# The scatter walk's one-hots of the lane rows, made on ACT instead of VectorE

### What does this kernel compute?

```python
x = _layernorm(x + _L0_gnn_ref(x, edge_index, edge_weight, 12500), axis=-1)
x = _layernorm(x + _L1_gnn_ref(x, edge_index, L1_gnn_W1, L1_gnn_b1, L1_gnn_W2, L1_gnn_b2), axis=-1)
x = _layernorm(x + _L2_gnn_ref(x, edge_attr_64, L2_gnn_W, ..., src, dst), axis=-1)
x = _layernorm(x + _L3_gnn_ref(x, edge_weight, L3_gnn_beta, L3_gnn_eps, edge_index), axis=-1)

# in _L3_gnn_ref: row = src, col = dst
xn = x / jnp.maximum(jnp.linalg.norm(x, axis=-1, keepdims=True), EPS_NORM)
ex = jnp.exp(alpha - amax[row_f])
denom = jax.ops.segment_sum(ex, row_f, num_segments=N)
a = ex / (denom[row_f] + EPS_SOFTMAX)
out = jax.ops.segment_sum(a[:, None] * xn[col_f], row_f, num_segments=N)
return (1.0 + eps[0]) * xn + out
```

### Which lines change?

The comparison that makes the one-hots of the lane rows leaves VectorE. ACT makes them in two instructions over 128x512 elements: the square of the lane row less the partition's own number, and then relu(1 - square), in place. A new semaphore stands between the two. In ACT's program the one-hots of group g come ahead of the rows and indices of group g-1. The wait for the loaded chunk moves to ACT as well. A column of negated partition numbers is made once at the start.

```diff
--- before.py
+++ after.py
@@ -161,6 +161,7 @@
         b2_sb = sb("b2_sb", [P, F])
         bn_sb = sb("bn_sb", [P, 6, F])
         pars = sb("pars", [P, 8])
+        minus_lane = sb("minus_lane", [P, 1])
         block_tmp = sb("block_tmp", [P, BODY])
         picked = sb("picked", [P, 2 * GROUP])
         mask = sb("mask", [P, 1])
@@ -247,6 +248,7 @@
         s.pair_in, s.pair_turned, s.pair_copied, s.pair_mm, s.pair_out = (
             sem(f"pair_{what}") for what in ("in", "turned", "copied", "mm", "out"))
         s.prepared = sem("prepared")
+        s.squared = sem("squared")
         s.lanes_x_in = sem("lanes_x_in")
         s.head_onehots = sem("head_onehots")
         s.head_matmuls = sem("head_matmuls")
@@ -349,6 +351,7 @@
                     dve.wait_ge(s.pool, n.pool)
                     run(nc.vector.tensor_scalar(ident[:, :], lanes_free[:, :], lane_id[:, 0:1], None, ALU.is_equal))
                     run(nc.vector.tensor_scalar(earlier[:, :], lanes_free[:, :], lane_id[:, 0:1], None, ALU.is_lt))
+                    run(nc.vector.tensor_scalar(minus_lane[:, :], lane_id[:, :], -1.0, None, ALU.mult))
                     dve.wait_ge(s.loaded, n.loaded)
 
                     run(nc.vector.tensor_scalar(pars[:, 5:6], pars[:, 0:1], -1.0, None, ALU.mult))
@@ -1406,17 +1409,7 @@
                     make_bins(slice(0, GROUP), 0)
                     with dve.Fori(0, ITS) as i:
                         for g in range(groups):
-                            k, half, slot = g * GROUP, g // 2 % 2, g % 2
-                            if slot == 0:
-                                dve.wait_ge(s.lane_loaded[half], i * 32 + (32 * ITS + 16 * (k // RING + 1)
-                                                                          + (16 if half == 0 else 0)))
-
-                            dve.wait_ge(s.spread, i * BODY + (k + GROUP))
-                            nc.vector.tensor_scalar(
-                                onehot2[:, slot * GROUP:(slot + 1) * GROUP, :].rearrange("p s e -> p (s e)"),
-                                bcast2[:, half, slot * GROUP * P:(slot + 1) * GROUP * P], lane_id[:, 0:1], None,
-                                ALU.is_equal).then_inc(s.lane_onehots, 1)
-
+                            k, slot = g * GROUP, g % 2
                             dve.wait_ge(s.bins_counted, i * (2 * groups) + (S // GROUP + 3 + 2 * g + 2))
                             dve.wait_ge(s.counts_read, i * (3 * groups) + (3 * g + 3))
                             nc.vector.tensor_tensor(places, hist[:, 0:KINDS * BINS], bin_starts,
@@ -1466,21 +1459,40 @@
 
                 @block.scalar
                 def _(act):
+                    def rows_out(i, g):
+
+                        k, slot = g * GROUP, g % 2
+                        act.wait_ge(s.spread, i * BODY + (3 * GROUP + k))
+                        act.wait_ge(s.rows_out[g % 4], i * (2 * 16 * GROUP) + (16 * GROUP * (k // RING) + 16))
+                        for j in range(GROUP):
+                            nc.scalar.activation(rows[:, (k + j) % RING, 0:FX], sums[:, slot * GROUP + j, 0:FX],
+                                                 ACT.Copy, scale=scratch[:, bass.ds(i * BODY + (k + j), 1)])
+                        nc.scalar.activation(
+                            rows[:, k % RING:k % RING + GROUP, FX:ROW].rearrange("p s o -> p (s o)"),
+                            src_col[:, bass.ds(i * BODY + k, GROUP)], ACT.Copy)
+                        act.wait_ge(s.placed, i * groups + (2 + g + 1))
+                        nc.scalar.activation(idx[:, k:k + GROUP], picked[:, slot * GROUP:(slot + 1) * GROUP],
+                                             ACT.Copy).then_inc(s.rows_ready, 1)
+
                     act.sem_inc(s.rows_ready, 2)
+                    act.sem_inc(s.squared, 1)
                     with act.Fori(0, ITS) as i:
                         for g in range(groups):
-                            k, slot = g * GROUP, g % 2
-                            act.wait_ge(s.spread, i * BODY + (3 * GROUP + k))
-                            act.wait_ge(s.rows_out[g % 4], i * (2 * 16 * GROUP) + (16 * GROUP * (k // RING) + 16))
-                            for j in range(GROUP):
-                                nc.scalar.activation(rows[:, (k + j) % RING, 0:FX], sums[:, slot * GROUP + j, 0:FX],
-                                                     ACT.Copy, scale=scratch[:, bass.ds(i * BODY + (k + j), 1)])
-                            nc.scalar.activation(
-                                rows[:, k % RING:k % RING + GROUP, FX:ROW].rearrange("p s o -> p (s o)"),
-                                src_col[:, bass.ds(i * BODY + k, GROUP)], ACT.Copy)
-                            act.wait_ge(s.placed, i * groups + (2 + g + 1))
-                            nc.scalar.activation(idx[:, k:k + GROUP], picked[:, slot * GROUP:(slot + 1) * GROUP],
-                                                 ACT.Copy).then_inc(s.rows_ready, 1)
+                            k, half, slot = g * GROUP, g // 2 % 2, g % 2
+                            if slot == 0:
+                                act.wait_ge(s.lane_loaded[half], i * 32 + (32 * ITS + 16 * (k // RING + 1)
+                                                                          + (16 if half == 0 else 0)))
+                            hot = onehot2[:, slot * GROUP:(slot + 1) * GROUP, :].rearrange("p s e -> p (s e)")
+                            act.wait_ge(s.spread, i * BODY + (k + GROUP))
+                            nc.scalar.activation(hot, bcast2[:, half, slot * GROUP * P:(slot + 1) * GROUP * P],
+                                                 ACT.Square, bias=minus_lane[:, 0:1]).then_inc(s.squared, 1)
+                            act.wait_ge(s.squared, i * groups + (g + 2))
+                            nc.scalar.activation(hot, hot, ACT.Relu, bias=ones[:, 0:1],
+                                                 scale=-1.0).then_inc(s.lane_onehots, 1)
+                            if g == 0:
+                                continue
+                            rows_out(i, g - 1)
+                        rows_out(i, groups - 1)
 
                 @block.sync
                 def _(sp):
```

### What does the profiler show before the change?

The page is one execution under the profiler, slowest core; times in us unless marked ns, Lnnn a source line. Parts: engine busy times, 40 slices in busy tenths (PEclk is TensorE's granted clock), DMA queues, the critical chain, the costliest instruction groups (busy, mean ns, idle before and its releaser), DMA issues. The chain is left out here.

```text
span 23530.5 us, 336550 instructions
## 1 busy us (share of the span) xinstructions
PE 15424.1 (66%) x61874; PEld 12772.7 (54%) x61875; DVE 13138.9 (56%) x37073; ACT 3767.4 (16%) x16076; POOL 16058.3 (68%) x16784
## 2 busy tenths in 40 slices
PE   2333333577777776666666577777757777777897
PEld 2333333477676754444444577777744444444787
DVE  4666666566666653333333566666665555555556
ACT  1222222100000000000000244444432222222000
POOL 6777777677777777777775677777747777777200
PEclk6555555555555555555555555555556667767788
DMA  3222222100000000000001444444422222222344
GB/s 53 53 53 53 53 53 53 27 7 7 7 7 7 7 8 7 7 7 7 7 7 5 96 107 107 107 107 107 107 54 76 76 75 76 76 76 76 71 74 72
DMA packets 2267410, 1194.12 MB, mean 51 GB/s; under 512 B 1879355, under 2 KB 1999163, under 8 KB 2266779
## 3 DMA queue, kind: packets, MB, share of 16 engines
q1 hardware_dynamic: 1462240, 733.73, 12.6%
q0 software_dynamic: 535104, 396.38, 10.5%
q10 hardware_dynamic: 269568, 59.76, 1.4%
HBM read 1062.27 MB, written 125.82 MB: 50 GB/s over the span
## 5 line engine op out<-in xcount | busy, mean ns | idle before, releaser
L763 POOL DMA_INDIRECT rows<-hop,idx x6656 | 6295.4, 946 | 2077.4 <-issue 2050.4
L909 PEld LDWEIGHTS sums<-rows,onehot 128*128 128x128 f32 x13312 | 2963.6, 328 | 3509.2 <-issue 3509.2
L909 PE MATMUL sums<-rows,onehot 128*128 128x16 f32 x13312 | 3134.4, 376 | 2324.7 <-DMA rows<-hop,idx 2209.6
L881 DVE TENSOR_TENSOR acc<-acc,sums 128x16 f32 (+1 forms) x9984 | 1883.0, 189 | 4925.1 <-PE sums L909 3843.8
L1395 POOL DMA_INDIRECT sorted_rows<-rows,idx x3328 | 3307.8, 994 | 1111.7 <-issue 970.5
L763 POOL DMA_INDIRECT rows<-nodes,idx x3328 | 3201.6, 962 | 1134.6 <-issue 1079.1
L763 POOL DMA_INDIRECT rows<-in_x,idx x3328 | 3147.7, 946 | 1066.5 <-issue 927.2
L909 PE MATMUL sums<-side,onehot 128*128 128x65 f32 x6656 | 1614.6, 421 | 2573.9 <-ACT side L792 2233.0
L909 PEld LDWEIGHTS sums<-side,onehot 128*128 128x128 f32 x6656 | 1482.0, 328 | 2706.5 <-DVE onehot L815 1911.2
L1309 PE MATMUL sums<-bcast,onehot 128*128 128x130 f32 x6656 | 1694.1, 434 | 660.6 <-ACT bcast L1367 384.5
L815 DVE TENSOR_TENSOR onehot<-pb,lane_col_tile 128x512 f32<-128x512 f32 x2497 | 1727.4, 692 | 641.9 <-issue 624.7
(11 more groups left out here) (301 smaller groups left out, 19685.0 us busy)
## 6 DMA issues: line engine op xcount, KB each, us to landing
bcast<-lane SPq DMA_DIRECT2D x833, 512.0 KB
onehot<-in_edge_attr SPq DMA_DIRECT2D x3328, 32.0 KB
rows<-hop,idx POOLq DMA_INDIRECT x6656
scratch<-in_edge_attr SPq DMA_DIRECT2D x3328, 32.0 KB
scratch<-sorted_rows SPq DMA_DIRECT2D x1664, 33.0 KB, 1.8
scratch<-sorted_rows ACTq DMA_DIRECT2D x1664, 33.0 KB, 1.8
rows<-in_x,idx POOLq DMA_INDIRECT x3328
rows<-nodes,idx POOLq DMA_INDIRECT x3328
```

Of the source, the lines that this page charges most:

```text
L763: pool.indirect_dma_start(out=rows[:, k % RING, 0:width], out_offset=None, in_=table, in_offset=bass.IndirectOffsetOnAxis(ap=idx[:, k:k + ...
L881: nc.vector.tensor_tensor(to, to, sums[:, j % SUMS, 0:width], ALU.add).then_inc(s.adds, 1)
L909: nc.tensor.matmul(sums[:, j % SUMS, 0:width], onehot[:, j % (2 * GROUP), :], of, start=True, stop=True).then_inc(s.matmuls, 1)
```

### How fast was the old version?

| | us |
|---|---|
| median of 3 runs | 23507.71 (23491.67 to 23510.59) |
| the profiled execution | 23532.31 |
| its span | 23530.5 |
| POOL (GpSimd) busy | 16058.3 (68%) |
| PE (TensorE) busy | 15424.1 (66%) |
| DVE (VectorE) busy | 13138.9 (56%) |
| ACT (ScalarE) busy | 3767.4 (16%) |

### Did it help?

New time over old: 1.0043, so close to no change.

The changed kernel takes 23620.14 us (median of 20 runs, 23516.85 to 23685.68) against 23504.98 us (20 runs, 23404.44 to 23661.58). The ratio is 1.0043, 95% interval 1.0029 to 1.0057: slower by some 100 us. Single runs of either kernel scatter by 170 to 260 us, so one profiled run says little of a difference of 100.

The account below looks back on a forecast made before the run. The prediction took the scatter walk's loop between VectorE and TensorE, 5.27 us per group, to set the pace. Compare removed 0 us, ACT's work 0 us: 23508 + 0 - 0, put at 23500 us, range 23430 to 23570 us.

Parts of the forecast that it names:

- the loop of VectorE and TensorE sets the walk's pace: Scatter walk: VectorE makes bins, TensorE counts them, VectorE goes on; 740 groups in 3900 us, 5.27 us each, set the pace.
- the compare that VectorE lost lies beside it: Scatter walk: L1415, 525 ns per group, ends 1.30 us before the counts come; removal only lengthens VectorE's wait, 0 us.
- The prediction's sign that GpSimd keeps nearly the same pace: Scatter walk: GpSimd's four row stores, 3980 ns busy, with gaps 3900.1 us in all, run at nearly the loop's pace.
- ACT's two instructions fit into its gap: Scatter walk: square and relu cost about 1.1 to 1.3 us; ACT idles 4.05 us per group before the rows.
- Nothing is added to the path: 0 us: Scatter walk: one-hots are made in ACT's gap, a group ahead of their matmuls; rows and indices leave as before, 0 us.
- the sum: Whole kernel: 23508 + 0 - 0, put at 23500 us as GpSimd may lose less to VectorE's copies.
- The rival for faster: Scatter walk: GpSimd sets the pace, L1415 slows its 3328 stores by 25 ns each; 83 us gained, 23425 us; faster 0.20.
- The chance of 0.14 for slower: Scatter walk: ACT late with indices makes the kernel slower by over 0.2%, chance 0.14.

### Why was the prediction wrong?

It put the change at 0 us, 23500 us with a range up to 23570; the kernel takes 23620, 0.43% more.

**The main cause.** The change takes 18 instructions out of VectorE's program ahead of a later loop that it doesn't touch, the one of the sorted sums (`sorted_sums`). In each iteration of that loop one VectorE instruction, at a fixed place counted from the program's start, begins about 100 ns late. Before, this fell where VectorE waits anyway; after, it falls on an add that TensorE waits for: 0.41 us of idle time ahead of it instead of 0.31, and 25120 instead of 25020 ns for the iteration at full clock. With 21 semaphore waits that are already met put ahead of the loop and the whole change kept, the iteration was 25014 ns and the kernel took 23508.1 us, ratio 1.0006 (0.9988 to 1.0024); with 56 of them it was 25019 ns and 23495.2 us, ratio 0.9993 (0.9976 to 1.0010). Without waits the changed kernel stood at 1.0043 (1.0029 to 1.0057) and, run again, at 1.0027 (1.0012 to 1.0043). The test the other way agrees, but is weak: in the kernel before the change, 18 such waits put the late instruction on such an add, and it took 23566.1 us, ratio 1.0020 (1.0001 to 1.0038); 20 of them, one instruction more, gave 0.9989 (0.9972 to 1.0007). Not ruled out by a run of its own is that met waits help the changed kernel in some further way; in the kernel before, 20 and 33 of them brought no gain that the intervals show.

**Where the 100 us go.** 51 iterations of 100 ns are 5 us at most. Most of the rest goes with the clock. Over 35 runs of the kernel before, the time falls by 25.5 us for each 0.001 of mean granted clock (correlation -0.97), and the changed kernel was granted 0.5634 instead of their 0.5665. By that, an estimate is 0.0031 x 25.5 = 79 us, of 108 us between the means of 20 runs each (23616.6 and 23509.1); some 24 us are left that no run assigns. In the two profiled runs the sorted loop took 1481.6 us at 0.85 and 1588.8 us at 0.77 of full clock, with 174 and 273 groups at the lower level, 1.2 GHz. One trace of each doesn't prove it, since the loop took 1385 to 1610 us over the eleven profiled executions of this study, and 1467 us in the kernel before with 18 waits, in spite of its longer iteration. That the changed kernel is granted less clock while its iteration is long rests on the run means: 0.5634 and 0.5640 without added waits, 0.5671 and 0.5673 with 21 and 56. How 100 ns do this is not shown. The Trainium skill, page "TensorE: Matmul & The Clock Gate" (Part 1), says that a hardware monitor sets the clock by how busy TensorE has been, between 1.2 and 2.4 GHz; the traces agree in the two levels, and the run means above fit a clock that answers to slightly longer pauses of TensorE, though no single trace shows it.

**What the late instruction is** stays open; the runs show only that it goes by the count of instructions. The page "Runtime: NRT & Kernel Launch" of the Trainium skill (Instruction fetch mechanics) says that the sequencer refills its instructions in blocks of 16 KiB, 256 of them, and that the cost of crossing a block's end is "mostly hidden". One late instruction in a loop at a place fixed in the program would fit such a crossing, but no run here shows that it is one; where it fell on a critical add it was not hidden, at about 100 ns each time.

**Step by step.**
- That the loop of VectorE and TensorE sets the walk's pace, and that the compare that VectorE lost lies beside it: right. With the compare left out alone the kernel took 23564.3 us, ratio 1.0007 (0.9987 to 1.0026). (This ratio is estimated from single runs; the kernel before had a median of 23517.4 us beside it.) The walk took 4377 to 4406 us in all eleven profiled executions, 4383.7 before and 4397.1 and 4379.6 in the changed kernel's two. VectorE's part of the loop is 2.69 us a group in both traces, and TensorE's counting goes by the clock, about 1.6 us at the full and 3.0 us at the lower level. The prediction's sign that GpSimd keeps nearly the same pace, busy time and gaps of 3900.1 us together, was none: the stretch it read is 3900 us long, so they add up to that at any pace.
- That ACT's two instructions fit into its gap: right, but under-sized. They were put at 1.1 to 1.3 us by a one-row copy's 558 ns; they are 0.72 us each, 1.44 us. ACT still idles 2.67 us a group. With ACT's work added to the kernel before the time was 23520.7 us, ratio 1.0001 (0.9979 to 1.0023).
- "Nothing is added to the path: 0 us", and with it the sum: this is the step that failed. The sum covered the walk alone and put every stage behind it at nothing without a reason. Their source was the same, but their place in VectorE's program was not, and the sorted sums' iteration went from 25020 to 25120 ns with less clock granted: some 100 us in the kernel's time.
- The rival for faster, that GpSimd is slowed by the compare and sets the pace: half of it holds. The stores took 980 to 983 ns in the five traces without VectorE's compare. With it they took 995 ns in the first trace but 989 ns in the five others, so the compare is worth some 8 ns, not the 14 that the first pair of traces shows. And GpSimd idled longer instead, 954 us before and 1005 us after in 3900. The Trainium skill's "GPSIMD Engine Reference" (8. Key points) says that GpSimd shares its SBUF interfaces with VectorE and that it contends with VectorE instructions in a 2-port mode or with two SBUF inputs; the 8 ns agree with such a contention, but no run shows in which way this compare contends.
- The chance of 0.14 for slower was tied to late indices of ACT. GpSimd's wait for them went from 91.6 to 117.1 us in 3900, but it was already 101 to 113 us in three traces of kernels with the walk of before, and the walk was no longer for it.

### What carries over to other kernels?

A change that adds or removes instructions shifts all code behind it on that engine, and a loop that is tight between two engines can lose or win by that alone. When a small loss can't be found in the stage that was edited, lay the instructions of one iteration of the untouched stages over each other in both traces, and try a few already met waits ahead of the loop before the change is thrown away: here 21 of them brought the ratio from 1.0043 to 1.0006. And where TensorE's clock switches between its levels, 0.1 us in a loop can cost many times its own length; judge by the mean granted clock of many runs, since one trace's share of full clock is mostly chance.

### What did the runs show of the hardware?

- One VectorE instruction of a loop of 119 recorded instructions starts about 100 ns late, at a place fixed by the count from the program's start; it moved by 1, 10, 17, 18 and 7 rows as instructions were put in or taken out.
- n already met waits in a row on VectorE ran as n/2 rounded down plus 1 instructions, starting about 98 ns apart (18 as 10, 20 and 21 as 11, 33 as 17, 56 as 29).
- A granted clock 0.001 higher in the mean of the whole program was worth 25.5 us of 23500, with the cause of its scatter from run to run not found.
- ACT's square and relu of 128x512 elements with a bias column took 721 and 722 ns, where a copy of 1x512 took 558 ns.
- GpSimd's indirect stores took 989 ns on average with one 525 ns VectorE compare of 128x512 elements to every four of them (995 ns in one trace of six), and 980 to 983 ns without it.
